# Attention and routed experts on one core: where in a slot the Sync queue starts its large transfers, and where the first norm's steps stand

**Profile.** How to read it: one execution, slowest core, us unless ns; L and a number is a source line. 1 busy time by engine, 2 the same in 40 slices (tenths; PEclk the granted TensorE clock), 3 DMA queues, 4 the chain that set the end, 5 groups by cost and what they waited for, 6 DMA issues and landing times. The chain is left out here.

```text
span 2892.4 us, 46257 instructions
## 1 busy us (share of the span) xinstructions
PE 2517.9 (87%) x13728; PEld 1494.9 (52%) x13729; DVE 1271.6 (44%) x2618; ACT 947.0 (33%) x1474; POOL 635.0 (22%) x960
## 2 busy tenths in 40 slices
PE   4788998988899889789988889886599999999994
PEld 2445554555555545455554545554366666666662
DVE  4545654555465565465546545564212122221211
ACT  1234433343343343234334334442122222222221
POOL 0011211221132122013113212314322222222221
PEclk9799997798799889879979977997799999999997
DMA  3323123122213212312221322214222222222225
GB/s 135 75 67 92 35 88 99 33 91 78 68 56 117 64 42 89 115 29 87 91 52 50 103 85 83 56 47 159 69 44 45 45 46 46 46 46 44 45 46 138
DMA packets 122987, 205.73 MB, mean 71 GB/s; under 512 B 13424, under 2 KB 80624, under 8 KB 121904
## 3 DMA queue, kind: packets, MB, share of 16 engines
q1 hardware_dynamic: 94592, 163.12, 19.2%
q0 software_dynamic: 25824, 35.01, 7.2%
q10 hardware_dynamic: 2384, 5.24, 0.6%
HBM read 107.50 MB, written 103.16 MB: 73 GB/s over the span
## 5 line engine op out<-in xcount | busy, mean ns | idle before, releaser
L627 ACT ACTIVATE shared<-ring 128x1024 f32<-128x1024 f32 (+3 forms) x768 | 613.1, 811 | 1016.3 <-PE ring L1195 765.5
L786 DVE TENSOR_REDUCE maxima<-ring 128x2 f32<-128x1024 f32 (+3 forms) x768 | 706.8, 953 | 508.2 <-PE ring L1182 377.5
L1182 PE MATMUL ring<-KT,QT 96*128 96x512 f32 (+3 forms) x1536 | 515.0, 435 | 111.6 <-DVE maxima L786 74.8
L1195 PE MATMUL ring<-QT,KT 100*128 100x512 f32 (+3 forms) x1536 | 516.8, 426 | 79.3 <-DMA QT<-shift_rows 64.7
L532 POOL TENSOR_SCALAR_AFFINE_SELECT shared<-shared 128x256 f32<-128x256 f32 x512 | 209.5, 412 | 1512.4 <-ACT shared L627 1467.8
L1480 PE MATMUL ring<-shared,xT 128*128 x1088 | 513.7, 595 | 1.2 <-DVE work L1437 0.7
L1233 PE MATMUL OB<-shared,V 128*32 128x256 f32 (+2 forms) x4864 | 429.8, 419 | 15.4 <-POOL shared L532 10.8
L1182 PEld LDWEIGHTS ring<-KT,QT 96*128 96x128 f32 x1536 | 278.5, 213 | 266.0 <-DVE maxima L786 136.1
L1195 PEld LDWEIGHTS ring<-QT,KT 100*128 100x128 f32 x1536 | 275.1, 216 | 177.0 <-issue 86.6
L1382 POOL DMA_INDIRECT sums<-rows x136 | 211.4, 1554 | 596.1 <-DVE rows L1444 574.3
L1437 DVE TENSOR_TENSOR work<-work,ring 128x512 f32<-128x512 f32 x136 | 93.6, 688 | 472.7 <-PE ring L1480 472.7
(11 more groups left out here) (149 smaller groups left out, 1605.0 us busy)
## 6 DMA issues: line engine op xcount, KB each, us to landing
split_qk<-shared SPq DMA_DIRECT2D x96, 512.0 KB, 3.7
QT<-split_qk SPq DMA_DIRECT2D x64, 384.0 KB, 4.8
KT<-split_qk SPq DMA_DIRECT2D x128, 192.0 KB, 5.3
rows<-routed SPq DMA_DIRECT2D x136, 129.0 KB, 2.0
xin<-x SPq DMA_DIRECT2D x16, 512.0 KB, 9.4
shared<-x SPq DMA_DIRECT2D x8, 1024.0 KB, 6.2
sums<-shared SPq DMA_DIRECT2D x8, 1024.0 KB, 8.0
shared<-gate_w SPq DMA_DIRECT2D x4, 1024.0 KB, 4.9
```

The costliest lines, as they stand in the source:

```text
L627: act.activation(probs[kt % 3][:, :, lo:hi], scores_pair(use.bank, hi - lo), ACT.Exp, scale=float(HD) ** -0.5).then_inc(s_act, 1)
L786: dve.tensor_reduce(maxima[:, :, qt, piece], scores, AX.X, ALU.max).then_inc(s_dve, 1)
L1182: last = pe.matmul(use.bank[:, j * 512:j * 512 + n], QT[par][0:ROWS, qt * P:(qt + 1) * P], KT[par][j][0:ROWS, lo:hi], start=True, stop=not ...
L1195: last = pe.matmul(use.bank[:, j * 512:j * 512 + hi - lo], KT[par][j][0:SCORED, kt * P:(kt + 1) * P], QT[par][0:SCORED, lo:hi], start=True ...
```

**Old kernel.**

| | before |
|---|---|
| median of 3 runs | 2896.07 us (2889.96 to 2896.42) |
| profiled execution, its own time | 2894.56 us |
| its span | 2892.4 us |
| mean granted TensorE clock | 0.899 |
| TensorE busy | 2517.9 us, 87% |
| VectorE busy | 1271.6 us, 44% |
| ScalarE busy | 947.0 us, 33% |
| GpSimd busy | 635.0 us, 22% |
| ScalarE's transfer of the shift rows (L619) | 64 times, 16 KB each |
| row loads of one pair (L383 and twice L386) | 64 times, 768 KB |
| load of the next x (L351) | 16 issues of 512 KB |
| store of x2 (L396), load of the residual (L400) | 8 each by the Sync queue, 1024 KB |

**Computes.**

```python
def attention(x):
    qkv = (x @ qkv_w + qkv_b).reshape(b, s, 3, h, hd)
    logits = where(causal_mask, -inf, einsum('bqhd,bkhd->bhqk', q, k)) * scale
    out = einsum('bhqk,bkhd->bqhd', softmax(logits), v).reshape(b, s, d)
    return out @ out_w + out_b

def ffn(x):
    r_in = x * rsqrt(mean(x * x) + 1e-6) * rsqrt(d) * router_scale
    probs = softmax(r_in @ router_w)
    # top 2 of 8 experts, weights renormalised over the two, times per_expert_scale
    act = gelu(x @ gate0[e]) * (x @ gate1[e])
    return sum over the chosen e of combine[e] * (act @ linear[e])

x = x + attention(layernorm(x))
x = x + ffn(layernorm(x))
```

**Modification.** The Sync queue waits in every slot until TensorE has filled the bank of the slot's second shifted scores ("exp", 1), before anything else of the slot. The row loads stand ahead of the x2 store and the residual load, and their own wait on an earlier slot's end is gone. VectorE's 20 steps of the first norm stand at steps 5 to 11 of slot 0 and not at steps 0 to 11.

```diff
-        OUTPUT_AT, SHIFTED_AT = 3, 9
+        OUTPUT_AT, SHIFTED_AT, FIRST_NORM_AT = 3, 9, 5
...
                 def slot(b, s, before, behind):
                     flags = before, behind
+                    hold(s_filled, Use(b, flags, s, "exp", 1).filled)
                     if behind and s == 0:
                         hold(s_xn, (b + 1) * NT)
                         load_x(b + 1)
+                    if s < PAIRS - 2 or behind:
+                        b2, s2 = (b, s + 2) if s < PAIRS - 2 else (b + 1, s + 2 - PAIRS)
+                        if s == PAIRS - 2:
+                            for n in range(2):
+                                hold(s_split[n], (b + 2) * 2 * 48)
+                        load_rows(b2, s2)
                     if before and s == 5:
                         hold(s_x2, b * NT)
                         sp.dma_start(x2_rows[b - 1], xres[:]).then_inc(s_x2out, 16)
...
                         hold(s_x2out, b * 16)
                         hold(s_h, b * NT)
                         sp.dma_start(xres[:], x_rows[b]).then_inc(s_res, 16)
-                    if s < PAIRS - 2 or behind:
-                        b2, s2 = (b, s + 2) if s < PAIRS - 2 else (b + 1, s + 2 - PAIRS)
-                        if s == PAIRS - 2:
-                            for n in range(2):
-                                hold(s_split[n], (b + 2) * 2 * 48)
-                        hold(s_filled, uses_before_slot("pe", b, flags, max(s - 1, 0)))
-                        load_rows(b2, s2)
...
                 def beside(b, s, u, before, behind):
                     flags = before, behind
                     if behind:
-                        if s == 0:
-                            for i in range(u * FIRST_STEPS // STEPS, (u + 1) * FIRST_STEPS // STEPS):
+                        if s == 0 and u >= FIRST_NORM_AT:
+                            steps = STEPS - FIRST_NORM_AT
+                            for i in range((u - FIRST_NORM_AT) * FIRST_STEPS // steps,
+                                           (u - FIRST_NORM_AT + 1) * FIRST_STEPS // steps):
                                 first_norm_step(b + 1, i)
```

**Effect.** The changed kernel takes 2796.21 us (median of 4 runs, 2784.21 to 2801.69) against 2896.24 us for the kernel before in the same comparison.

A forecast was written before the change was run, and what follows sets the result against it. TensorE was taken to bound the attention phase, the first two thirds of the span. Waits, last sequence, clock and sequence starts summed to 2896 - 50 - 2 - 25 - 8 = 2811 us, range 2770 to 2858 us.

The forecast's parts named there:

- The waits: TensorE's waits for shift rows, nearly all starting slots 5 and 6: about 50 us to go, 2 us in the last sequence.
- The clock: Behind those waits the granted clock is 0.56 for 13 us; about 2 us each over twelve places, 25 us less.
- The start of a sequence: TensorE stood 2.51 us beside the row loads at a sequence's start; holding these saves 8 us over six starts.
- The norm's place: The first norm's steps in slot 0 change place, not number; no term in the sum, VectorE should wait little.
- The way to a slower kernel: x lands after step 5, VectorE delays maxima and shift rows, TensorE's clock falls: near 2915 us; slower given 0.03.
- Its idle time of 60 us: The forecast's terms besides the clock: 50 us of waits, 2 us in the last sequence, 8 us at sequence starts.

**Why the prediction was right, and where its terms were off.**

**The main cause.** The gain comes from large Sync transfers that no longer run while the 16 KB of shift rows are on their way at the end of slots 4 and 5. The shift rows are the negated row maxima, and TensorE's first shifted scores of a slot wait for them. A Sync wait added in slots 5 and 6 alone, with everything else as before, gave a ratio of 0.9711 (2808.1 us against 2887.6 us), against 0.965 for the whole change. Between the two profiled executions slots 5 and 6 of the six sequences of the loop are 86 us shorter, of 99 us in all; 12 us are slot 0. Put back alone, the residual load of 1 MB again made TensorE wait up to 2.6 us at slot 6's start and brought the ratio from 0.965 to 0.9715; the intervals just overlap, but slot 6 alone was 17.9 us longer over six sequences.

**The waits, predicted 52 us: the right mechanism, a smaller return.** The prediction took the 52.9 us that TensorE waited for the shift rows and expected about 50 us of them to go, and 2 us in the last sequence. The waits went, 0.8 us are left in the same slots. But TensorE's idle time in slots 5 and 6 of the six sequences fell by only 41.5 us: in one of them the wait of 6.5 us was gone and the idle time fell by 5.3 us, as other waits of up to 0.4 us stood in its place. The last sequence gained 2.2 us, of which 0.9 us is matmul time. In all, TensorE stands still for 61.9 us less (374.5 to 312.6 us). How the wait comes about is shown by the residual load put back alone: issued 3.5 us ahead of the shift rows it made no wait, 2.4 to 2.6 us ahead 0.7 to 1.1 us, 1.1 to 1.3 us ahead 2.2 to 2.6 us. The Trainium skill, page "DMA: Bandwidth & Descriptors", section "Issuing engines are not separate DMA queues", says that transfers started by the scalar, sync or gpsimd engine run on the same 16 DMA engines and interleave. The trace agrees on the shared engines: while the Sync queue held them at 96 to 114%, the 36 packets of ScalarE's queue stood, and the first of them ran 5.3 us after the issue; by themselves they were through in 2.1 us. The interleaving is seen only behind those 5.3 us, when 27 of them ran beside 69 of the Sync queue's in one microsecond.

**The clock, predicted 25 us, came out at 37 us.** This is the term that was too small. The prediction had twelve places, the starts of slots 5 and 6 in six sequences, and counted 2 us each. In these slots the same matmuls took 44.4 us less, 3.7 us a place; in one of them, 201 matmuls in 28.88 us and in 24.88 us. The other slots of the six sequences took 10.1 us more, slot 0 most (4.6 us), so that over the whole kernel the 13728 matmuls went from 2517.9 to 2480.7 us, 37.2 us less. That the clock falls there because the engine stood idle was shown by filling the waits of the kernel before with matmuls on discarded data. The ratio was 0.9947 (0.9924 to 0.997), and the work that was there before took 27.0 us less in the twelve slots. At the seven of the twelve places where 1.13 us of wait or less was left, the granted clock behind it was 1.00; at the five with 1.21 to 2.71 us left it was 0.51 to 0.66. No length of wait decides it by itself: in slot 5 of the kernel before, where TensorE waited 2.7 to 4.1 us the slot later gained 6.2 to 7.9 us, and where it waited 1.5 us it gained 1.4 and 2.2 us, and in the kernel with the norm's steps alone moved the clock stayed at 1.00 behind a wait of 1.34 us. The Trainium skill, page "TensorE: Matmul & The Clock Gate", Part 1, says that the clock is 1.2 GHz after idleness and 2.4 GHz after sustained work; the trace agrees, with both levels in the same slot: 0.50 of full speed in the 10 us behind a wait of 6.47 us, and 1.00 some 6 us later.

**The start of a sequence, predicted 8 us, came out at 12 us for another reason.** This step was wrong in its mechanism, and that the sum came out near is in part luck. The prediction took TensorE's 2.51 us ahead of the first scores for a thing that the row loads beside it had made long. It is still 2.45 us with no transfer beside it. What went is the wait behind it: before, VectorE took up the first maxima only at 1287.97, 3.9 us after the scores were begun at 1284.08, and TensorE then stood 2.56 us for a bank; after, it took them up 2.37 us behind the scores, released by TensorE itself, and TensorE did not stand. Slot 0 lost 16.7 us of idle time over the six sequences and took 4.6 us more for its matmuls. With the two row loads put back at the sequence's start, VectorE came 3.78 us behind the scores and slot 0 was 1.5 to 2.5 us longer in five of six sequences. These loads run beside a VectorE that has nothing to wait for in the profile at the loop's return; the packets of the instruction queues (q8, q14) in those microseconds point to its code being fetched, which is argued and not shown. And the whole kernel with those loads put back took 2796.1 us, as fast as without: the 10 us were made up by a higher clock in slots 2 and 4, and no run shows that the loads had to do with that. So this part of the gain is real in slot 0, and open for the kernel.

**The norm's place, predicted as nothing, right.** With the norm's steps moved alone the ratio is 0.9997 (0.997 to 1.0024). With them left in place and the Sync order changed, it is 0.9675. The move is what lets x be loaded in slot 0 at all. The way to a slower kernel, VectorE waiting for x, did not come about, but not by the margin that the prediction had. It gave the load about 13 us against a landing of 9.4 us, 11.5 us at most; VectorE's first statistics in fact start 7.9 to 10.6 us after the load's issue, so with the old landing times VectorE would have waited in some sequences. What saved it is that x now lands in 4.4 us at the median and 5.0 us at most. It is now issued ahead of its slot's row loads, where it went out behind the residual load and two pairs' row loads before; that this is the reason is argued and not shown.

**The sum.** The forecast was 15 us above the measured 2796 us. Its idle time of 60 us against 61.9 us is near because two misses cancel: slots 5 and 6 gave 41.5 us and not 50 us, slot 0 gave 16.7 us and not 8 us. The clock, 25 us against 37.2 us, is most of what is left.

**What to carry to other kernels.**

Find the small transfer that an engine waits for at each stage's start, and look at what the DMA engines do between its issue and its landing; if a large transfer with slack is there, one wait on its issuing queue may be all that is needed. Count the granted clock with the wait, but place by place: in the slots with the long waits, 41.5 us less idle time came with 44.4 us less matmul time, while in slot 0 16.7 us less idle time came with 4.6 us more. Split a result into TensorE's busy and not busy time before explaining it, since at equal instructions the busy part here was the clock, and it can hide 10 us of waits, as the row loads put back in slot 0 showed.

**What the runs showed of the hardware that was not expected.**

A 16 KB transfer on one queue did not slip in between the packets of another queue's transfers when it was issued: none of its packets ran for 5.3 us after the issue in the kernel before, and about 3 us behind a single load of 1 MB, where they came just as that load ran out. The Trainium skill's page "DMA: Bandwidth & Descriptors", section "Issuing engines are not separate DMA queues", says that such queues interleave; in the first 5.3 us none did, and the measurement decides. Behind them 27 of the 36 packets ran beside 69 of the Sync queue's in one microsecond, so the engines can mix the two; what held the small transfer back until then is not shown. Matmuls whose result is thrown away made a kernel faster: 154 of them, 37 us of work, put ahead of waits of 1.5 to 8.2 us, for 15 us less by the ratio of 0.9947. How long the small transfer is held up depends on how far the large one has run: 1 MB started 3.5 us ahead cost nothing, started 1.1 us ahead up to 2.6 us. And a slot can get slower through the clock with no wait nearby: slot 4 of sequence 6 took 34.2 us before and 36.7 us after, with the same work, at a granted clock of 0.95 and of 0.86.
